# Where VectorE splits the first-layer weights of experts 2 and 3

### Which function is being tuned?

```python
h = tok(x)                                    # patches @ W.T + b, 192 wide
q, k, v = split(layernorm(h) @ W_attn.T)      # 12 heads; q and k in two parts of 8, v of 16
o1, o2 = softmax(q1 @ k1.T * scale) @ v, softmax(q2 @ k2.T * scale) @ v    # over the heads of a token
h = h + (o1 - lam_full * o2) * (1 - LAMBDA_INIT) @ W_out.T
xt = layernorm(h)
expert = argmax(softmax(xt @ gate_w + gate_b - gate_center))
hid = gelu(einsum('tc,ech->eth', xt, w1) + b1)         # w1: 4 experts x 192 x 768
out = einsum('eth,ehc->etc', hid, w2) + b2
h = h + out[expert]
```

### What was edited?

The splits of experts 2 and 3 leave turns 10 and 11 and come at the start of turn 98 + 7 = 105, two turns behind the last tile's probabilities (turn 103). The condition that picked the turn by its place in a round of 14 (`STEPS`) now takes the turn's number. SyncE's stores of these two experts' parts leave the place behind the third patch load and come after the last one.

```diff
-    SPLIT_IN = {4: (0, 1), 10: (2,), 11: (3,)}
+    SPLIT_IN = {4: (0, 1), N // 128 + 7: (2, 3)}
...
             for g in range(2, GROUPS):
                 sp.wait_ge(patch_done, (g - 1) * GT)
                 load_patches(sp, c, a, g % 2, g * GTOK)
-                if g == 2:
-                    for e in range(2, E):
-                        store_part(e)
+            for e in range(2, E):
+                store_part(e)
...
             def step(i, u):
-                for e in SPLIT_IN.get(u, ()) if isinstance(i, int) and i == 0 else ():
+                for e in SPLIT_IN.get(i * STEPS + u, ()):
                     low, high = c["w1"][e % 2], w1_high[e % 2]
                     dve.wait_ge(c["w1_loaded"][e % 2], 48 * (e // 2 + 1))
                     nc.vector.tensor_scalar(high[:].bitcast(I32), low[:].bitcast(I32), UPPER, None,
```

### Where does the old version spend its time?

How to read it: one execution, slowest core, us unless ns; L and a number is a source line. 1 busy time by engine, 2 the same in 40 slices (tenths; PEclk the granted TensorE clock), 3 DMA queues, 4 the chain that set the end, 5 groups by cost and what they waited for, 6 DMA issues and landing times.

```text
span 1248.1 us, 24056 instructions
## 1 busy us (share of the span) xinstructions
PE 1132.1 (91%) x7728; PEld 1104.5 (88%) x7728; DVE 903.9 (72%) x1261; ACT 631.0 (51%) x2007; POOL 872.6 (70%) x851
## 2 busy tenths in 40 slices
PE   4778999999999999999999975199999999999995
PEld 3678999999999999999999965199999999999995
DVE  2699999999999999999999992344444444444441
ACT  1554666766667667666666652033333433433431
POOL 1176889999999999999999998344454454454452
PEclk9888999999999999999999997599999999999998
DMA  8873120230321203202210000767777777777770
GB/s 270 252 145 131 53 102 15 102 105 15 102 82 38 102 17 103 103 17 102 81 39 14 14 17 26 249 197 260 226 250 252 253 252 252 253 249 252 250 251 4
DMA packets 72209, 171.64 MB, mean 138 GB/s; under 512 B 23774, under 2 KB 45610, under 8 KB 67520
## 3 DMA queue, kind: packets, MB, share of 16 engines
q1 hardware_dynamic: 62240, 151.07, 37.3%
q0 software_dynamic: 9888, 19.54, 4.4%
HBM read 142.64 MB, written 31.68 MB: 140 GB/s over the span
## 4 chain that ended last, share of the span: by engine, by line
POOL 48%; PE 38%; DVE 5%; issue 4%; DMA 1%; ACT 1%; POOLq 0%; SPq 0%; DVEq 0%; ACTq 0%
POOL at_av_prod L801 31%; PE experts_p_oe L1097 17%; PE experts_p_he L1084 15%; POOL rows L815 8%; POOL at_rstd L774 2%; POOL at_weight L792 2%; PE experts_p_te L1073 2%; PE at_p_h L469 2%; DVE at_qk_prod L628 2%; POOL at_rstd_h L774 2%; DVE at_score L657 1%; PE at_p_yT L488 1%; PE at_p_qkv L516 1%; POOL at_veps L772 1%; POOL at_shift L785 1%
## 5 line engine op out<-in xcount | busy, mean ns | idle before, releaser
L801 POOL TENSOR_TENSOR at_av_prod<-at_weight,at_qv 128x1536 f32<-128x1536 f32 x196 | 441.4, 2273 | 3.9
L628 DVE TENSOR_TENSOR at_qk_prod<-at_qv,at_p_qkv 128x2304 f32<-128x2304 f32 x98 | 249.9, 2550 | 16.6 <-ACT at_qv L605 11.5
L657 DVE TENSOR_REDUCE at_score<-at_qk_prod 128x288 f32<-128x2304 f32 x98 | 249.7, 2548 | 1.3
L1058 ACT ACTIVATE experts_hT<-experts_p_he,w 128x384 f32<-128x384 f32 x216 | 125.7, 582 | 231.9 <-PE experts_p_he L1084 226.8
L992 POOL DMA_INDIRECT out<-experts_y_out,experts_token x108 | 109.7, 1016 | 185.7 <-DVE experts_y_out L1039 177.0
L488 PE MATMUL at_p_yT<-ident,at_av_prod 128*128 128x128 f32 x1764 | 212.4, 275 | 8.9 <-POOL at_av_prod L801 8.8
L469 PE MATMUL at_p_h<-WT,x_sb 128*128 128x196 f32 x1176 | 215.8, 334 | 4.3 <-PEq L132 2.9
L1097 PE MATMUL experts_p_oe<-w,experts_hT 128*128 128x192 f32 x1296 | 216.6, 326 | 0.0
L1097 PEld LDWEIGHTS experts_p_oe<-w,experts_hT 128*128 128x128 f32 x1296 | 209.8, 190 | 0.0
L488 PEld LDWEIGHTS at_p_yT<-ident,at_av_prod 128*128 128x128 f32 x1764 | 197.4, 143 | 10.7 <-POOL at_av_prod L801 10.6
L1084 PE MATMUL experts_p_he<-experts_xn_part,w_part 128*128 128x384 f32 x1080 | 201.3, 344 | 1.8 <-DVE experts_xn_part L1027 1.8
(11 more groups left out here) (143 smaller groups left out, 1505.7 us busy)
## 6 DMA issues: line engine op xcount, KB each, us to landing
w_part<-w_part SPq DMA_DIRECT2D x36, 1536.0 KB, 6.6
x_sb<-xT SPq DMA_DIRECT2D x84, 448.0 KB, 6.0
w<-w_rows SPq DMA_DIRECT2D x36, 675.0 KB, 4.0
experts_x_in<-rows SPq DMA_DIRECT2D x36, 288.0 KB, 3.3
experts_x_in<-rows SPq DMA_DIRECT2D x36, 103.5 KB, 3.1
w_part<-at_w_high SPq DMA_DIRECT2D x4, 768.0 KB, 4.4
w_part<-w SPq DMA_DIRECT2D x4, 768.0 KB, 6.4
w_rows<-w SPq DMA_DIRECT2D x4, 576.0 KB, 12.3
```

The costliest lines, as they stand in the source:

```text
L628: nc.vector.tensor_tensor(qk_prod[:], q.broadcast_to([128, HEADS, HEADS, DV]), k, ALU.mult).then_inc(qk_done, 1)
L657: nc.vector.reduce_sum(score[t.parity][:, t.two * HEADS:(t.two + 1) * HEADS] .rearrange("p h k s -> p (h k s)"), qk_prod[:].rearrange("p ( ...
L801: last = nc.gpsimd.tensor_tensor(piece.rearrange("p (k h d) -> p k h d", k=HEADS, h=h1 - h0), w[:, :, h0:h1].broadcast_to(shape), v.unsque ...
L1058: nc.scalar.activation(hT[:, m, :], p_h[(KH * u + m) % 4][:, 0:TILE], ACT.Gelu, bias=b1[u][:, m:m + 1]).then_inc(gelu_done, 1)
```

### How fast was the old version?

| | |
|---|---|
| median of 3 runs | 1248.78 us (1245.64 to 1249.58) |
| profiled execution: time, span | 1250.11 us, 1248.1 us |
| granted TensorE clock, mean over the span | 0.969 |
| TensorE busy (matmuls) | 1132.1 us, 91% |
| VectorE busy | 903.9 us, 72% |
| GpSimd busy | 872.6 us, 70% |
| ScalarE busy | 631.0 us, 51% |
| stores of a part of w1, median from issue to landing | 4.4 us (upper bits), 6.4 us (remainder) |
| read of the first expert's parts issued | at 789.43 us |

### What did the forecast say?

VectorE was taken to set the pace in turns 10 and 11, and GpSimd to be the path at attention's end. Saving 9.5 us less 1.5, 8 net from 1248.8, gave about 1240.6 us, range 1237 to 1244.5.

### Faster or slower?

Change in run time: -0.51%.

The changed kernel took 1241.44 us (median of 10 runs, 1240.17 to 1243.84) beside 1249.02 us of the kernel before (10 runs, 1245.64 to 1253.14): 7.6 us less, ratio 0.9949 with a 95% interval of 0.9938 to 0.9961. The profiled execution took 1240.77 us, its span was 1238.8 us.

The account below looks back on a forecast made before the run.

Parts of the forecast that it names:

- 8 us net: Whole kernel: 9.5 us saved in attention less 1.5 us more on GpSimd's path at its end.
- VectorE sets the pace in turns 10 and 11: Attention, turns 10 and 11: the splits' four instructions run back to back with score work, costing VectorE 10.6 us.
- TensorE gives back 8 us surely, 9.5 us in all: Turns 10 and 11: TensorE, waiting for VectorE's products, yields about 4 us per turn, more if its clock holds.
- GpSimd carries the head start to the end of attention: From turn 19 on: GpSimd, nearly full, keeps the time gained earlier until attention ends; no separate size given.
- The splits cost GpSimd 1.5 us at the end: End of attention: GpSimd's last two pairs of products by the values take 5.20 us instead of 4.46 each.
- The splits take at most 10.7 us and fit behind the last softmax, with stores done in time: Behind the last softmax: splits fit VectorE's 20.47 us idle; stores done some 10 us before the first expert's read.

Follow-up runs that it names:

- the second comparison: The changed kernel measured again, unaltered, beside the kernel before on one chip: 1240.97 us (6 runs) against 1248.04 us, ratio 0.9938.

### Why was the prediction right, and where its terms were off?

The main cause: the change takes the two splits out of two turns in which VectorE set the pace, which saves 10.35 us, and puts them beside GpSimd's last work, which costs 3.46 us. That is 6.9 us net by the traces; measured were 7.6 us (1249.02 to 1241.44 us), and 7.1 us in the second comparison (1248.04 to 1240.97 us). The prediction had 8 us net and 1240.6 us. It came near in part by luck, because two mis-sized terms partly cancelled. (The prediction's last subtraction is off by 0.2 us as well: 1248.8 less 8 is 1240.8.)

- **VectorE sets the pace in turns 10 and 11: right.** The distance between the score products around the two turns fell from 31.02 to 20.67 us. With the stores alone moved, and the splits left in their turns, it stayed at 31.03 us and the kernel at 1247.61 us beside 1248.04.
- **TensorE gives back 8 us surely, 9.5 us in all: too low by 0.85 us.** The prediction took TensorE's idle time, about 4 us in each of the two turns, as sure, and more only if TensorE's clock held; it counted a part of that. Both came true in full. Over the same distance between score products TensorE's idle time fell from 7.99 to 0.27 us, and its busy time from 23.03 to 20.40 us, as its mean granted clock rose from 0.90, with the pauses, to 1.00, without them. VectorE never waits for it there, and all of VectorE's 10.35 us came back; the 23.03 us of before would not have fitted into the 20.67.
- **GpSimd carries the head start to the end of attention: right.** The last tile's score products start 12.42 us earlier, 10.35 of them from the change and 2.13 there already before any changed instruction (to within 0.1 us).
- **The splits cost GpSimd 1.5 us at the end: too low by 2.0 us.** This is the term that failed. The prediction took 0.74 us for each of two pairs of products, from one pair that lasted 5.20 instead of 4.46 us beside a split in turn 11. But GpSimd had idle time around that pair, and what the split held up beyond it was not in that number: in the same trace a small instruction of GpSimd, 0.19 us long elsewhere, took 1.14 us beside that split's subtraction (its line is the first below). By 0.74 and 0.95 us for each split, an estimate from that turn alone, two splits come to 3.4 us. At the end of attention GpSimd has no idle time to hide in. Its scatter took 0.62 us longer, its sum of weights 0.73 and the first pair of products 2.11 (6.57 instead of 4.46 us); the second pair came after the splits and lost nothing. With the two splits left out these three were 1.01, 0.68 and 4.46 us again, and the kernel took 1238.53 us beside the changed kernel's 1240.97 on the same chip.
- **What would have bounded it.** The same two instructions for experts 0 and 1, with GpSimd idle, took 0.96 and 1.76 us in the kernel before: 5.4 us for two splits. Had the prediction let GpSimd stand still for all of that, its cost would have come to 5.4 us, and the measured 3.46 us lies below.
- **The splits take at most 10.7 us and fit behind the last softmax, with stores done in time: right.** They took 8.5 us, and the last store was issued 27 us ahead of the first read.

The lines of the kernel before behind two of these points, GpSimd's small instruction beside the split of expert 3 and the split of expert 0:

```profile
103.49 1.14 POOL L772 TENSOR_SCALAR at_veps<-at_squares 128x2 f32<-128x2 f32 x1 [0.52 <-ACT at_unread L576]
```

```profile
29.80 0.96 DVE L615 TENSOR_SCALAR at_w_high<-w 128x1536 int32<-128x1536 int32 x1
30.80 1.76 DVE L618 TENSOR_TENSOR w<-w,at_w_high 128x1536 f32<-128x1536 f32 x1
```

By their lengths the two engines stop each other here rather than slow each other evenly. The second subtraction took 4.38 us instead of 1.76, from 748.44 us on, where half the speed would have made it 3.5. Of the pair of products beside it, the first, over 128x1536, took 3.53 us instead of 2.94 and ended at 751.20 us; the second, over 128x768, took 3.07 us instead of 1.55 (first the changed kernel, then the kernel before):

```profile
751.16 3.07 POOL L800 TENSOR_TENSOR at_av_prod<-at_weight,at_qv 128x768 f32<-128x768 f32 x1
```

```profile
761.64 1.55 POOL L801 TENSOR_TENSOR at_av_prod<-at_weight,at_qv 128x768 f32<-128x768 f32 x1
```

From the end of the first product to its own end the subtraction had 1.62 us, about its length alone, and the second product's extra length is 1.52 us: it looks as if the subtraction stood until the first product was done, and then the second product until the subtraction was. The Trainium skill, in "SBUF — State Buffer", section "Who interferes with whom", says that a VectorE instruction with two inputs in SBUF contends with a GpSimd instruction that reads SBUF, over a port pair held as "an exclusive lock". This trace agrees in kind, by the lengths just given. Who held the pair at each moment no run here shows.

Holding the splits until GpSimd's products were done won back the products' part of the cost (24.40 us to their end, as before), and the kernel took 1239.61 us. About 2.2 us remained, since three of GpSimd's scatters then took 2.58 us longer in all, and the last gate's work follows them. VectorE's idle 20.47 us at the end of attention were free for VectorE alone.

### What carries over to other kernels?

Work moved out of a turn where its engine sets the pace is worth nearly its whole length there (10.35 of 10.66 us here), if the neighbours can follow; here that took TensorE's idle time and the higher clock that it had once its pauses were gone. The distance between two like instructions on either side measures it, free of what chance does elsewhere in the profile. An engine's idle stretch is not free room: look at what the engine that it disturbs does in that stretch, and set the moved work's length when alone (5.4 us here, for a cost of 3.46) against the reading from one slowed neighbour that had idle time around it (1.5 us).

### What did the runs show of the hardware?

An indirect DMA's issue on GpSimd is held up by VectorE's work too. Beside mask and subtraction of 128x1536 float32 the issues took 1.60 to 2.20 us instead of 0.96 to 1.01; the longest, 2.20 us from 761.55 us on, had only a subtraction beside it (761.16 to 762.92 us). It was not the DMA engines: the next issue, with them busy at a share of 1.00, took 0.96 us. The two sides lose differently by what they meet: next to scatters the splits kept their lengths of 0.95 and 1.76 us, and next to products the second subtraction took 4.38 us.
